# Second biases of a mixture of experts as one F32R product of stacked parts, and the last output tile in two halves

**Profile.** One profiled execution on the slowest core, in us unless ns is written; L12 is line 12 of the kernel. 1 busy time (PEld: TensorE's weight loads), 2 busy tenths in 40 slices (PEclk: granted clock), 3 DMA queues, 4 the chain that ended last, 5 costly groups with the idle time before them and its releaser, 6 DMA issues.

```text
span 559.0 us, 11730 instructions
## 1 busy us (share of the span) xinstructions
PE 542.9 (97%) x4790; PEld 488.2 (87%) x4790; DVE 355.5 (64%) x529; ACT 264.1 (47%) x463; POOL 85.7 (15%) x91
## 2 busy tenths in 40 slices
PE   6999999999999999999999999999999999999997
PEld 6999978999978999879999876785789999999996
DVE  7546776456685547584557585457767676676643
ACT  3215476124585134683224683565545554445521
POOL 4300752000742001822000002122000000000000
PEclk8999999999999999999999999999999999999999
DMA  8689913297822497622396893040335454645201
GB/s 302 199 240 248 236 55 104 80 239 192 207 77 73 119 246 188 164 79 66 72 230 141 216 408 164 2 152 1 117 131 205 162 198 169 225 155 220 75 1 38
DMA packets 34633, 86.64 MB, mean 155 GB/s; under 512 B 5373, under 2 KB 12541, under 8 KB 30344
## 3 DMA queue, kind: packets, MB, share of 16 engines
q1 hardware_dynamic: 25322, 66.18, 40.0%
q10 hardware_dynamic: 9264, 19.79, 11.4%
HBM read 59.20 MB, written 1.59 MB: 109 GB/s over the span
## 4 chain that ended last, share of the span: by engine, by line
PE 84%; DVE 6%; issue 3%; ACT 3%; DMA 3%; ACTq 1%; SPq 0%; DVEq 0%
PE TP L578 30%; PE O L578 12%; PE TP L710 10%; PE S L578 9%; PE O L725 6%; PE S L684 5%; PE TP L584 3%; PE S L584 3%; DVE nmx L1259 2%; ACT c_hi L1013 1%; PE S L861 1%; PE O L584 1%; DVE c_lo L1220 1%; DMA wraw<-xwT 1%; DMA craw<-ctxT 1%
## 5 line engine op out<-in xcount | busy, mean ns | idle before, releaser
L1057 ACT ACTIVATE prob<-S,nmx 128x1024 f32<-128x1024 f32 x64 | 71.6, 1119 | 39.1 <-DVE nmx L1259 37.5
L1259 DVE TENSOR_REDUCE nmx<-S 128x1 f32<-128x1024 f32 x64 | 77.8, 1216 | 13.3 <-PE S L684 13.3
L578 PE MATMUL TP<-c_hi,w_hi 128*128 128x256 f32 x256 | 75.2, 294 | 4.3 <-DVE c_lo L1214 2.8
L578 PE MATMUL TP<-c_hi,w_lo 128*128 128x256 f32 x256 | 72.9, 285 | 0.0
L578 PE MATMUL TP<-c_lo,w_hi 128*128 128x256 f32 x256 | 72.9, 285 | 0.0
L710 PE MATMUL TP<-ident,prob 128*128 128x128 f32 x512 | 66.7, 276 | 0.0
L710 PEld LDWEIGHTS TP<-ident,prob 128*128 128x128 f32 x512 | 57.1, 140 | 9.0 <-issue 4.8
L1369 DVE TENSOR_TENSOR e_lo<-eraw,e_hi 128x2048 fp32r<-128x2048 f32 x27 | 61.7, 2284 | 3.3 <-ACT e_hi L1109 3.2
L1303 DVE COPY pt<-TP 128x512 f32<-128x512 f32 x64 | 43.8, 684 | 30.7 <-PE TP L710 30.2
L578 PE MATMUL TP<-x_hi,e_hi 128*128 128x256 f32 x208 | 58.7, 282 | 0.0
L578 PE MATMUL TP<-x_lo,e_hi 128*128 128x256 f32 x208 | 58.6, 282 | 0.0
(11 more groups left out here) (191 smaller groups left out, 1212.8 us busy)
## 6 DMA issues: line engine op xcount, KB each, us to landing
eraw<-w SPq DMA_DIRECT2D x27, 1024.0 KB, 4.8
kst<-pt SPq DMA_DIRECT2D x192, 128.0 KB, 3.5
craw<-ctxT ACTq DMA_DIRECT2D x29, 512.0 KB, 4.3
wraw<-xwT ACTq DMA_DIRECT2D x8, 512.0 KB, 5.3
craw<-ctxT SPq DMA_DIRECT2D x3, 512.0 KB, 8.2
qst<-q_parts SPq DMA_DIRECT2D x18, 64.0 KB, 2.9
prob<-xwT SPq DMA_DIRECT2D x1, 1024.0 KB, 9.0
q_parts<-prob SPq DMA_DIRECT2D x2, 512.0 KB, 3.3
```

The lines of the kernel that those rows point to most:

```text
L578: mm = nc.tensor.matmul(out_ap, l, r, start=(ic == 0 and n == 0), stop=(ic == IC - 1 and n == 2))
L1057: nc.scalar.activation(home(h), S[:, 2 * (u % 2):2 * (u % 2) + 2, :].rearrange("p n k -> p (n k)"), ACT.Exp, bias=nmx[one], accum_out=den[ ...
L1259: nc.vector.tensor_reduce(nmx[:, h // HPC, half, h % HPC:h % HPC + 1], S[:, 2 * (u % 2):2 * (u % 2) + 2, :].rearrange("p n k -> p (n k)"), ...
```

**Old kernel.**

| what | value |
|---|---|
| time, median of 3 (lowest to highest) | 562.11 us (561.73 to 562.26) |
| the profiled execution's own time, and its span | 560.85 us, 559.0 us |
| mean granted TensorE clock | 0.997 |
| PE busy | 542.9 us (97%) |
| DVE, ACT, POOL busy | 355.5 us (64%), 264.1 us (47%), 85.7 us (15%) |
| in 426.0 to 555.8 us, PE busy, DVE busy, POOL busy | 129.76, 81.79, 0.00 us |
| output stores: two of 256 KB, median from issue to landing | 2.1 us |

**Task.**

```python
def _L0_ffn_ref(x, gate_w, w1, b1, w2, b2, w3, b3, sw1, sb1, sw2, sb2, sw3, sb3):
    xt = x.reshape(-1, D)
    scores = jax.nn.softmax((xt @ gate_w.T).astype(jnp.float32), axis=-1)
    top_vals, top_idx = lax.top_k(scores, TOP_K)
    combine = jnp.sum(jax.nn.one_hot(top_idx, N_EXPERTS) * weights[..., None], axis=1)
    def body(acc, p):
        W1, B1, W2, B2, W3, B3, c = p
        h = jax.nn.silu(xt @ W1 + B1) * (xt @ W3 + B3)
        return (acc + c[:, None] * (h @ W2 + B2), None)
    y, _ = lax.scan(body, jnp.zeros_like(xt), (w1, b1, w2, b2, w3, b3, combine.T))
    z = jax.nn.silu(xt @ sw1 + sb1) * (xt @ sw3 + sb3) @ sw2 + sb2
    return (y + z).reshape(Bx, Sx, D)
x = x + _L0_xattn_ref(_layernorm(x), ctx_1024, ...)   # 2 x 128 rows attend to 2 x 2048
x = x + _L0_attn_ref(_layernorm(x), ...)
x = x + _L0_ffn_ref(_layernorm(x), ...)               # 8 experts, 2 of them per row, and a shared one
```

**Modification.** The nine biases and the nine weights of each row are each split into a high and a low F32R part, and stacked in three groups of rows at 0, 32 and 64 (biases high, high, low; weights high, low, high), zero between, 96 rows in all. One F32R product of the stacks replaces the F32 product. POOL zeroes the buffers and makes the parts; three small loads bring the biases in place of one. TensorE's transposes of the weights move from behind expert 0's third block to behind expert 1's first, and DVE's copy of them from ahead of expert 0's fourth block to ahead of expert 1's second. The last expert's outputs for the second half of the rows are made in two halves of 256 columns, the second in another bank, each with its own addition and store.

```diff
--- before.py
+++ after.py
@@ -79,6 +79,8 @@
 E = 8
 NE = E + 1
 GATE_STEPS = 3 + 6 * B
+
+KG = 3 * HD
 FC = 4
 
 
@@ -180,7 +182,9 @@
         rb_v = sb("rb_v", [P, D], F32, late)
         gw = sb("gw", [P, IC, E], F32, late)
         ebs = sb("ebs", [P, 2, NE, FC], F32, late)
-        b2s = sb("b2s", [NE, D], F32, late)
+        b2s = sb("b2s", [KG, D], F32, late)
+        b2p = sb("b2p", [KG, D], F32R, late)
+        combp = sb("combp", [P, B, KG], F32R, late)
         causal = sb("causal", [P, T], F32, late)
         causal_r = sb("causal_r", [P, T], F32R, late)
         ident_r = sb("ident_r", [P, P], F32R, late)
@@ -196,7 +200,7 @@
         top8 = sb("top8", [P, B, 8], F32, late)
         gsm = sb("gsm", [P, B, 4], F32, late)
         comb = sb("comb", [P, B, NE], F32, late)
-        combT = sb("combT", [NE, TOK], F32, late)
+        combT = sb("combT", [KG, TOK], F32R, late)
         self_ = ExitStack()
         q_s = sb("q_s", [P, IC, TOK], F32, self_)
         k_s = sb("k_s", [P, IC, TOK], F32, self_)
@@ -268,6 +272,7 @@
 
         gate_mm, gate_step, gate_exp, combT_mm, combT_out, b2_mm, acc_step = (
             sem(n) for n in ("gate_mm", "gate_step", "gate_exp", "combT_mm", "combT_out", "b2_mm", "acc_step"))
+        b2_in, parts_zero, b2_split, comb_split = (sem(n) for n in ("b2_in", "parts_zero", "b2_split", "comb_split"))
         eraw_in = [sem(f"eraw_in_{n}") for n in ("w1", "w3", "w2")]
         e_hi_made, e_made = sem("e_hi_made"), sem("e_made")
         h_mm, silu_made, g_made, g_hi_made, g_split, y_mm = (
@@ -374,6 +379,12 @@
             bank = {"x": (0, 1), "q": (2, 1), "k": (3, 2), "v": (0, 3), "o": (2, 3)}[what][b]
             return TP[:, bank, :] if bank < 3 else O[:, :]
 
+        def down_parts(e, slot, b):
+
+            if isinstance(e, int) and e == NE - 1 and b == B - 1:
+                return [(2 * slot + b + 2 * n, slice(n * D // 2, (n + 1) * D // 2)) for n in range(2)]
+            return [(2 * slot + b, slice(0, D))]
+
         def up_bank(f):
 
             return TP[:, f, :] if f < 3 else O[:, :]
@@ -442,7 +453,9 @@
             sp.dma_start(rb_v[:, :], rowbias[2].partition_broadcast(P)).then_inc(rb_v_in, 16)
             sp.dma_start(gw[:, :, :], gateT).then_inc(ffn_small_in, 16)
             sp.dma_start(ebs[:, :, :, :], eb).then_inc(ffn_small_in, 16)
-            sp.dma_start(b2s[:, :], eb2).then_inc(ffn_small_in, 16)
+            sp.wait_ge(parts_zero, 1)
+            for part in range(3):
+                sp.dma_start(b2s[part * HD:part * HD + NE, :], eb2).then_inc(b2_in, 16)
             sp.wait_ge(s_mm, STAGES * UNITS)
 
             def expert(e, slot, first_one, last_one):
@@ -454,9 +467,10 @@
 
             all_experts(sp, expert)
             for b in range(B):
-                sp.wait_ge(acc_step, B * NE + b + 1)
-                sp.dma_start(out[b], x1[:, b, :]).then_inc(out_stored, 16)
-            sp.wait_ge(out_stored, 16 * B)
+                for n, (_bank, cols) in enumerate(down_parts(NE - 1, 0, b)):
+                    sp.wait_ge(acc_step, B * NE + b + n + 1)
+                    sp.dma_start(out[b][:, cols], x1[:, b, cols]).then_inc(out_stored, 16)
+            sp.wait_ge(out_stored, 16 * (B + 1))
 
 
         @block.gpsimd
@@ -552,6 +566,7 @@
             for s in range(STAGES):
                 stage(s)
             pool.wait_ge(v_mm, STAGES * NCH)
+            nc.gpsimd.memset(b2s[:, :], 0.0).then_inc(parts_zero, 1)
             nc.gpsimd.memset(causal[:, :], 0.0).then_inc(consts, 1)
             pool.wait_ge(consts, 4)
             nc.gpsimd.affine_select(out=causal[:, :], in_=causal[:, :], compare_op=ALU.is_ge, fill=NEG,
@@ -565,6 +580,22 @@
                 pool.wait_ge(ss_rd, n + 1)
                 nc.gpsimd.tensor_tensor(sc_s[:, n], sc_s[:, n], srd[:, n, :].unsqueeze(2).to_broadcast([P, IC, T]),
                                         ALU.mult).then_inc(ss_normed, 1)
+
+
+            pool.wait_ge(b2_in, 48)
+            nc.gpsimd.tensor_copy(b2p[:, :], b2s[:, :]).then_inc(b2_split, 1)
+            pool.wait_ge(b2_split, 1)
+            third = slice(2 * HD, KG)
+            nc.gpsimd.tensor_tensor(b2p[third, :], b2s[third, :], f32(b2p[third, :]), ALU.subtract).then_inc(b2_split, 1)
+
+            pool.wait_ge(b2_split, 2)
+            nc.gpsimd.memset(f32(combp[:, :, :]), 0.0).then_inc(parts_zero, 1)
+            pool.wait_ge(parts_zero, 2)
+            pool.wait_ge(gate_step, GATE_STEPS)
+            for part in (0, 2):
+                nc.gpsimd.tensor_copy(combp[:, :, part * HD:part * HD + NE], comb[:, :, :]).then_inc(comb_split, 1)
+            pool.wait_ge(comb_split, 2)
+            nc.gpsimd.tensor_tensor(combp[:, :, HD:HD + NE], comb[:, :, :], f32(combp[:, :, 0:NE]), ALU.subtract).then_inc(comb_split, 1)
 
 
         @block.tensor
@@ -894,7 +925,7 @@
             multiply_meanwhile(WARM_ROWS[1])
 
             def gate():
-                pe.wait_ge(ffn_small_in, 48)
+                pe.wait_ge(ffn_small_in, 32)
                 pe.wait_ge(xT_out, 3 * B)
                 for b in range(B):
                     mm = plain(TP[:, 2, b * E:(b + 1) * E], lambda ic: xnT[:, ic, b * T:(b + 1) * T], lambda ic: gw[:, ic, :])
@@ -902,15 +933,16 @@
 
             def weights_transposed():
 
-                pe.wait_ge(gate_step, GATE_STEPS)
+                pe.wait_ge(comb_split, 3)
                 for b in range(B):
-                    mm = nc.tensor.transpose(S[0:NE, 0, b * T:(b + 1) * T], comb[:, b, :], ident[:, :])
+                    mm = nc.tensor.transpose(S[0:KG, 0, b * T:(b + 1) * T], f32(combp[:, b, :]), ident[:, :])
                 mm.then_inc(combT_mm, 1)
 
             def second_biases():
                 pe.wait_ge(combT_out, 1)
+                pe.wait_ge(b2_split, 2)
                 for b in range(B):
-                    mm = nc.tensor.matmul(S[:, B + b, :], combT[:, b * T:(b + 1) * T], b2s[:, :], start=True, stop=True)
+                    mm = nc.tensor.matmul(S[:, B + b, :], combT[:, b * T:(b + 1) * T], b2p[:, :], start=True, stop=True)
                 mm.then_inc(b2_mm, 1)
 
             def first_up(slot):
@@ -960,11 +992,12 @@
                     pe.wait_ge(g_split, FC * e + ic + 1)
 
                 for b in range(B):
-                    mm = products(S[:, 2 * slot + b, :],
-                                  lambda ic: (g_hi[:, slot, ic, b * T:(b + 1) * T], g_lo[:, slot, ic, b * T:(b + 1) * T]),
-                                  lambda ic: (e_hi(slot)[:, 2, ic, :], e_lo(slot)[:, 2, ic, :]),
-                                  *([inner_ready] if b == 0 else []))
-                    mm.then_inc(y_mm, 1)
+                    for bank, cols in down_parts(e, slot, b):
+                        mm = products(S[:, bank, cols],
+                                      lambda ic: (g_hi[:, slot, ic, b * T:(b + 1) * T], g_lo[:, slot, ic, b * T:(b + 1) * T]),
+                                      lambda ic: (e_hi(slot)[:, 2, ic, cols], e_lo(slot)[:, 2, ic, cols]),
+                                      *([inner_ready] if b == 0 else []))
+                        mm.then_inc(y_mm, 1)
 
             def expert(e, slot, first_one, last_one):
                 for f in range(FC):
@@ -975,7 +1008,7 @@
                     up(e, slot, f)
                     if f == 0 and first_one:
                         gate()
-                    if f == 2 and first_one:
+                    if f == 0 and isinstance(e, int) and e == 1:
                         weights_transposed()
                 if last_one:
                     down(e, slot)
@@ -1166,7 +1199,7 @@
                     if f < 3 and not last_one and not (first_one and f < 2):
                         split_e(e + 1, 1 - slot, f)
                     act.wait_ge(h_mm, FC * e + f + 1)
-                    act.wait_ge(ffn_small_in, 48)
+                    act.wait_ge(ffn_small_in, 32)
                     nc.scalar.activation(silu[:, f % 2, :], up_bank(f)[:, 0:TOK], ACT.Silu,
                                          bias=ebs[:, 0, bass.ds(e, 1), f]).then_inc(silu_made, 1)
                     act.wait_ge(g_made, FC * e + f + 1)
@@ -1488,16 +1521,17 @@
             def add_expert(e, slot):
 
                 for b in range(B):
-                    dve.wait_ge(y_mm, B * e + b + 1)
                     dve.wait_ge(acc_step, B * (e + 1))
-                    nc.vector.scalar_tensor_tensor(x1[:, b, :], S[:, 2 * slot + b, :], comb[:, b, bass.ds(e, 1)],
-                                                   x1[:, b, :], ALU.mult, ALU.add).then_inc(acc_step, 1)
+                    for n, (bank, cols) in enumerate(down_parts(e, slot, b)):
+                        dve.wait_ge(y_mm, B * e + b + n + 1)
+                        nc.vector.scalar_tensor_tensor(x1[:, b, cols], S[:, bank, cols], comb[:, b, bass.ds(e, 1)],
+                                                       x1[:, b, cols], ALU.mult, ALU.add).then_inc(acc_step, 1)
 
             def expert(e, slot, first_one, last_one):
```

(4 more changed lines are left out.)

**Estimate beforehand.** TensorE was taken as the path from 409 us to the end. 562.1 + 4.7 (later outputs, product saving counted) + 1.7 (clock) - 0.7 (shorter end) = 567.8 us, range 565.6 to 569.4 us.

**After the run.** Slower: a run takes 1.1% more time than it did.

The changed kernel took 568.12 us (median of 5 runs, 567.80 to 568.41) against 562.11 us (561.73 to 563.0) before: a ratio of 1.0108, 95% interval 1.0097 to 1.0119, or 6.0 us slower.

The account below looks back on a forecast made before the run.

Parts of the forecast that it names:

- The clock's price: Behind TensorE's wait for the copy: about 3.4 us of work at 1.2 GHz would add 1.7 us.
- The place of the copy: In DVE's order, behind the split of expert 2's first weights: the moved copy ends near 423.9 us, before at 416.79.
- The idle stretch: Ahead of the second biases: TensorE, ready at about 417.6 us, stands idle for about 6.3 us.
- Nothing gives it back: Behind expert 0's outputs, 4.7 us later: TensorE is full, so none of the delay is recovered.
- The shorter product: Second biases, ahead of expert 0's outputs: one F32R pass takes about 0.48 us instead of 1.91, 1.4 us less.
- The shorter end: At the kernel's end: last addition takes half of 0.75 us, last store is half as large; 0.7 us saved together.
- POOL's work: POOL's work in the changed kernel: claimed off the path, with no term in the sum.

**Why the prediction was right.**

The prediction was 567.8 us; 568.12 us was measured. The mechanism was as forecast: a late copy, an idle TensorE and a fall of its clock behind that. The clock's price was put too low, and a gain of 0.3 us ahead of the product was not in the sum.

**Main cause.** DVE's copy of the transposed weights was moved behind the split of expert 2's first weights, in an engine that runs in program order. It now ended 20.9 us behind the first step of the gate instead of 14.3 us. TensorE needed it before that, stood idle for 6.42 us, and then ran its first 4.6 us of work at 1.2 GHz. With the copy alone put back in its old place, and all else of the change kept, the kernel took 559.65 us, 2.9 us less than before instead of 6.0 more. With the two moves alone in the kernel before, and nothing else of the change, it took 572.06 us, and TensorE waited the same 6.4 us.

**The place of the copy.** The prediction took the split's end in the old trace, 423.80 us, subtracted the copy's own time, and came to a copy that ends near 423.9 us. In the changed kernel it ended 20.92 us behind the first step of the gate (425.17 - 404.25), which in the old trace's time is 423.81 us. The idle stretch was put at 6.3 us; it was 6.42. What makes that place so late is ACT as well as DVE: DVE's work ahead of the split had waited 1.75 us for ACT, whose own split of 1.89 us stands ahead of what DVE needs. The old trace has that wait too, so the forecast held it by dating the place there.

**Nothing gives it back.** From the end of expert 0's outputs to the last addition both traces need the same time, 130.43 and 130.37 us: behind the delay TensorE is full, and other engines' slack is no use.

**The shorter product.** One F32R product in place of the F32 one was to save 1.4 us. In the changed kernel it shows as 1.91 - 1.22 = 0.7 us only, as it ran at the low clock. With the copy put back it took 0.53 us, 1.4 us less, as forecast, and the 24 products behind it took 5.50 us instead of 5.71, 0.2 us that the forecast did not hold. The Trainium skill, "FP8 and Floating Point Precision", "TensorE Precision Notes", says that true FP32 is four passes through the array. The trace agrees: the 24 F32R products behind the old one took 5.71 us, so two take 0.48 us, and the F32 one took four times that.

**The clock.** The fall of the clock behind the idle stretch was put at 1.7 us, from 3.4 us of work at half clock. The rows that it drew on show a clock of 0.50 near the start of the old trace and no such length, so this size was assumed; 4.6 us of work ran at 0.50. With TensorE kept busy by throwaway products inside the same wait, the granted clock stayed at 1.00, and the stretch up to the end of expert 0's outputs was 2.1 us shorter: so the term was undersized by 0.4 us, and it is what the idle time cost beyond itself. Against the kernel with the copy put back, in which TensorE did not wait, the same work took 2.3 us longer (8.34 to 6.03 us), half of the 4.6 us. The Trainium skill, "TensorE: Matmul & The Clock Gate", Part 1, says that the half rate is the default and that activity lifts it. The trace agrees: the clock fell while nothing ran and came back after 4.6 us of work.

**The shorter end.** The last output tile in two halves was to save 0.7 us; the span ends 2.56 us behind the start of the last addition, where it was 3.20, so 0.64 us. Of it 0.27 us is the addition (0.75 to 0.48 us, not to the half of it, 0.38) and some 0.4 us the store (2.1 to 1.7 us). Alone in the kernel before, the halved end gave 0.9 us (0.4 to 1.4). The Trainium skill, "DMA: Bandwidth & Descriptors", "Anatomy of one DMA", puts most of a small transfer's time into a fixed part, there for transfers that GpSimd issues. These stores are SyncE's, and the trace agrees in kind: half the bytes took 1.7 us where all took 2.1.

**POOL's work and the loads.** POOL's work was left out of the sum as off the path. In the changed kernel its last part ended at 410.9 us and the transposes that need it ran at 415.6 us. With the copy put back, all of them still in place, TensorE did not wait at all from 410 us to 440 us, and the kernel was faster than before. They cost nothing that the runs show.

**A gain not in the sum.** TensorE was done with what stands ahead of the biases 14.56 us behind the first step of the gate, before 14.86: 0.30 us sooner. The kernel before with the two moves alone has it too (14.58 us), so it comes with the moved transposes, ahead of which TensorE had waited for the last step of the gate.

The sum by the traces: 6.42 us of idle time and 2.1 of clock, less 1.4 of the product with the outputs behind it, 0.64 of the end, 0.30 ahead of the biases, and 0.06 behind expert 0's outputs, are 6.1 us. The times say 6.0.

**What to carry to other kernels.**

When a producer's small copy is moved, look at what then stands ahead of it in its own engine's program, what that waits for on other engines, and date it in the old trace; here a copy of 0.41 us, moved behind two parts of blocks and a split of 2.28 us, held a full TensorE for 6.4 us. In its old place, with the rest of the change kept, it was done only 0.3 us before TensorE asked for it. Of a change in several parts, ask of each part alone what it is worth: with the copy in its old place the rest gained 2.9 us by the times and 2.5 us by the traces: 1.4 the product, 0.2 the outputs behind it, 0.3 the moved transposes, 0.6 the end. A wait of TensorE costs more than its length when the clock falls in it: 2.1 us here on top of 6.4, and throwaway products inside the wait bought that back.

**What was not expected of the hardware.**

The same wait of 6.4 us had two prices. In the changed kernel 4.6 us of work ran at half clock behind it (2.1 us lost), in the kernel with the moves alone and the F32 product 7.1 us (3.4 us lost). The traces show the granted clock at 0.50 in both and do not show what decides when it comes back. From these two, an estimate for such a fall is 2 to 3.5 us.
